# No block for the constants, the last layer's weights in memory of their own, its last product by halves, new orders

**Profiler page.** The page is one execution under the profiler, slowest core; times in us unless marked ns, Lnnn a source line. Parts: engine busy times, 40 slices in busy tenths (PEclk is TensorE's granted clock), DMA queues, the critical chain, the costliest instruction groups (busy, mean ns, idle before and its releaser), DMA issues. The chain is left out here.

```text
span 273.6 us, 5106 instructions; the slowest of 8 cores (270.6 to 273.6 us)
## 1 busy us (share of the span) xinstructions
PE 256.5 (94%) x1716; PEld 211.8 (77%) x1716; DVE 176.7 (65%) x331; ACT 185.0 (68%) x499; POOL 163.1 (60%) x178
## 2 busy tenths in 40 slices
PE   5789999999998888889999999999999999997995
PEld 5556775489948767778988898899899898896873
DVE  0397897949455455856585756754595484977654
ACT  2068889888855448898876857686858868566320
POOL 1104745675885539898696897677914874041460
PEclk9999999999999999999999999999999999999799
DMA  3979900000000650364356353253039022385002
GB/s 94 289 234 302 338 17 1 2 0 2 0 2 2 174 212 8 119 217 158 116 162 224 88 183 115 68 204 115 1 83 291 16 77 79 94 188 178 1 2 77
DMA packets 9529, 31.02 MB, mean 113 GB/s; under 512 B 1568, under 2 KB 1824, under 8 KB 9504
## 3 DMA queue, kind: packets, MB, share of 16 engines
q1 hardware_dynamic: 9216, 30.17, 35.4%
q10 hardware_dynamic: 288, 0.52, 0.7%
HBM read 30.17 MB, written 0.52 MB: 112 GB/s over the span
## 5 line engine op out<-in xcount | busy, mean ns | idle before, releaser
L1031 POOL TENSOR_TENSOR l_wkq<-raw_kq,l_wkq 128x768 fp32r<-128x768 f32 x32 | 60.8, 1911 | 4.1 <-ACT l_wkq L878 4.1
L1056 POOL TENSOR_TENSOR p_norm<-p_exp,prec 128x512 f32<-128x512 f32 x16 | 17.4, 1090 | 20.2 <-DVE prec L1299 14.5
L1385 PE MATMUL tqp<-l_wo,oT 128*128 128x512 f32 x64 | 26.6, 416 | 0.1
L878 ACT ACTIVATE l_wkq<-raw_kq 128x768 fp32r<-128x768 f32 x32 | 26.3, 847 | 0.2
L1385 PE MATMUL op<-l_wkq,latent_t 128*128 128x512 f32 x64 | 26.1, 408 | 0.2 <-DVE qs L1284 0.2
L1387 PE MATMUL tqp<-l_wo,oT 128*128 128x512 f32 x64 | 25.8, 403 | 0.0
L1386 PE MATMUL tqp<-l_wo,oT 128*128 128x512 f32 x64 | 25.8, 403 | 0.0
L1386 PE MATMUL op<-l_wkq,latent_t 128*128 128x512 f32 x64 | 25.2, 393 | 0.0
L1387 PE MATMUL op<-l_wkq,latent_t 128*128 128x512 f32 x64 | 25.2, 393 | 0.0
L933 ACT ACTIVATE p_exp<-kp,bias 128x128 f32<-128x128 f32 x64 | 22.6, 369 | 1.7 <-DVE bias L1292 1.2
L991 POOL TENSOR_TENSOR qn<-qn,qrec 128x1024 f32<-128x1024 f32 x8 | 15.1, 1902 | 9.9 <-DVE qrec L1137 9.9
(11 more groups left out here) (253 smaller groups left out, 791.2 us busy)
## 6 DMA issues: line engine op xcount, KB each, us to landing
raw_kq<-in_l_w SPq DMA_DIRECT2D x16, 768.0 KB, 5.8
raw_kv<-in_l_w SPq DMA_DIRECT2D x8, 512.0 KB, 14.5
obuf<-in_l_w SPq DMA_DIRECT2D x8, 512.0 KB, 4.3
raw_wo<-in_l_w SPq DMA_DIRECT2D x8, 512.0 KB, 5.0
raw_kq<-in_f_wq SPq DMA_DIRECT2D x3, 256.0 KB, 9.0
raw_kq<-in_f_sc SPq DMA_DIRECT2D x3, 256.0 KB, 9.7
cn<-in_ctx SPq DMA_DIRECT2D x2, 256.0 KB, 6.8
xres<-in_x SPq DMA_DIRECT2D x2, 256.0 KB, 7.7
```

The lines of the kernel that those rows point to most:

```text
L878: nc.scalar.activation(kq(group, 0, q * KQ_PIECE, KQ_PIECE), raw_piece(raw_kq, q, KQ_PIECE), ACT.Copy).then_inc(S["kq_high"], 1)
L1031: nc.gpsimd.tensor_tensor(kq(group, 1, q * KQ_PIECE, KQ_PIECE), raw_piece(raw_kq, q, KQ_PIECE), plain(kq(group, 0, q * KQ_PIECE, KQ_PIECE) ...
L1056: nc.gpsimd.tensor_tensor(pn[:], pe_[:], spread(prec[:], P), ALU.mult).then_inc(S["p_normed"], 1)
L1385: nc.tensor.matmul(out, stationary[0], moving[0], start=first, stop=False)
```

**Starting point.**

- time, median of 3 (range): 274.21 us (274.10 to 275.68)
- span of the profiled execution, slowest core (7): 273.6 us
- PE busy, 1716 matmuls: 256.5 us (94%)
- DVE, ACT, POOL busy: 176.7, 185.0, 163.1 us
- read from HBM: 30.17 MB, mean 112 GB/s
- spans of cores 0, 1, 3, 4, 5, 6 (clock 0.999 to 1.000): 270.9, 272.0, 270.9, 270.9, 272.4, 270.6 us
- spans of cores 2 and 7 (both clock 0.994): 273.3, 273.6 us

**Task.**

```python
x = x + linear_attention(layernorm(x), ctx)     # 8 heads of 64, softmax over features (q), over tokens (k)
x = x + lora_ffn(layernorm(x))                  # router of 8 heads, rank 16, 512 -> 512
# grouped attention: 32 query heads, 8 key/value heads of 128, keys from ctx and x (64 + 64 rows a batch)
q = rms_norm(z @ Wq); k = rms_norm(kv @ Wk); v = kv @ Wv
x = x + softmax(q @ k.T / sqrt(128)) @ v @ Wo
# last layer: 512 x 512 integers and a scale for each 32 inputs
W = (w_q - 128.0) * scales
x = x + layernorm(x) @ W.T
```

**Patch.** The constants' memsets move from a block of their own into GpSimd's part of the main block; whoever needs them waits for a semaphore. The last layer's weights get memory of their own (all but one quarter, which takes a buffer of the layer before), and all eight transfers are issued with group 5 of the attention. The last product of the second pair is made in two halves of 256 columns, in two banks, each with its own addition and store. All four engines get new orders; in them f1_weight:0 to 3 stand among the steps of the attention and column_sums stand around output_project:14. The number of products is unchanged but for the twelve that become twice twelve half as wide.

```diff
             for group in range(1, L1_KV + 1):
...
+                if group == F1_GROUP:
+                    sp.wait_ge(S["zt_done"], HP)
+                    for c in range(HC):
+                        load_f1(c)
                 if group >= 2:
                     for h in range(2):
                         sp.wait_ge(S["wo_low"], PIECES * (group - 2) + (h + 1) * PIECES // 2)
                         load_o(sp, S, raw_wo, w_d, group - 1, h)
-                        if group == L1_KV and h == 0:
-
-                            sp.wait_ge(S["kq_low"], PIECES * L1_KV)
-                            for c in range(HC - 1):
-                                load_f1(c)
-            sp.wait_ge(S["wo_low"], PIECES * (L1_KV - 1) + PIECES // 2)
-            load_f1(HC - 1)
-            for k in range(HP):
-                sp.wait_ge(S["out_ready"], k + 1)
-                sp.dma_start(out[k * P:(k + 1) * P, :], pair_of(xres, k)).then_inc(S["stored"], 16)
+            for n, (k, half) in enumerate(((0, None), (1, 0), (1, 1))):
+                sp.wait_ge(S["out_ready"], n + 1)
+                sp.dma_start(out[k * P:(k + 1) * P, columns(half)], pair_of(xres, k)[:, columns(half)]).then_inc(
+                    S["stored"], 16)
...
             def f1_high(c):
                 act.wait_ge(S["w_made"], c + 1)
-                if c == 0:
-
-                    act.wait_ge(S["q_done"], HP * (L1_KV - 1))
-                nc.scalar.activation(f1_w[0][:, c, :], f1_loaded[c][0], ACT.Copy).then_inc(S["w_high1"], 1)
+                nc.scalar.activation(f1_w[0][c], f1_weights[c], ACT.Copy).then_inc(S["w_high1"], 1)
...
         @block.gpsimd
         def _(pool):
+            nc.gpsimd.memset(ident[:], 0.0).then_inc(S["const_made"], 1)
...
-        with nc.Block() as block:
-            @block.gpsimd
-            def _(pool):
...
-                nc.gpsimd.affine_select(out=ident[:], in_=ident[:], compare_op=ALU.not_equal, fill=1.0, base=0,
-                                        pattern=[[-1, P]], channel_multiplier=1).then_inc(made, 1)
-                pool.wait_ge(made, 2)
...
 PE_ORDER (end)
-    output_project:13 attend:14 transpose_probs:15 output_project:14 attend:15 column_sums:0 column_sums:1
-    transpose_u:0 output_project:15 column_sums:2 column_sums:3 transpose_u:1 last_ffn:0 last_ffn:1
+    output_project:12 attend:13 transpose_probs:14 scores:15 output_project:13 attend:14 column_sums:0
+    transpose_probs:15 column_sums:1 output_project:14 attend:15 column_sums:2 transpose_u:0 column_sums:3
+    output_project:15 last_ffn:0 transpose_u:1 last_ffn:1.0 last_ffn:1.1
 ACT_ORDER (end, before)
-    wo_high:7.1 probs_high:13 exp_scores:14 copy_queries:15 copy_keys:15 attended_high:13 probs_high:14 wo_high:7.2
-    wo_high:7.3 exp_scores:15 attended_high:14 probs_high:15 f1_high:0 f1_high:1 attended_high:15 f1_high:2
-    f1_high:3 u_high:0 u_high:1
```

More of the change, by code:

```diff
@@ L44 @@
 WARM_PRODUCTS = 15
-LAG = 3
+F1_GROUP = 5
 ATTENTION_STEPS = L1_KV * HP
@@ L59 @@
[L59 to L68, removed]
@@ new lines @@
+    project_q:0.1 context_project:0.0 context_project:0.1 transpose_k:0.1.0 project_k:0.2 project_q:0.2
+    transpose_k:0.1.1 context_keys:0 transpose_q:0.0.0 transpose_q:0.0.1 context_project:1.0 context_project:1.1
+    transpose_k:0.2.0 transpose_k:0.2.1 project_k:0.3 project_q:0.3 context:0.1 context:0.2 transpose_q:0.1.0
+    transpose_q:0.1.1 project_k:1.0 transpose_k:0.3.0 transpose_k:0.3.1 project_q:1.0 transpose_q:0.2.0
+    context_keys:1 transpose_q:0.2.1 context:0.3 project_k:1.1 transpose_k:1.0.0 transpose_k:1.0.1 mix:0
@@ new lines @@
+    transpose_q:0.3.0 transpose_q:0.3.1 project_q:1.1 project_k:1.2 output:0 context:1.0 transpose_k:1.1.0
+    project_q:1.2 project_k:1.3 context_project:2.0 transpose_k:1.1.1 transpose_q:1.0.0 context_project:2.1
+    transpose_q:1.0.1 sum_squares:0 transpose_k:1.2.0 project_q:1.3 context:1.1 context_keys:2 transpose_k:1.2.1
+    transpose_q:1.1.0 context_project:3.0 widen_norm:0 context_project:3.1 transpose_q:1.1.1 context_project:4.0
+    transpose_k:1.3.0 transpose_k:1.3.1 context_project:4.1 transpose_y:0 context:1.2 context:1.3 router_and_low:0
@@ new lines @@
+    context_keys:3 transpose_q:1.2.0 transpose_q:1.2.1 mix:1 transpose_q:1.3.0 transpose_low:0 transpose_q:1.3.1
+    ffn_output:0 output:1 transpose_z:0 sum_squares:1 context_project:5.0 context_project:5.1 widen_norm:1
+    context_keys:4 context_project:6.0 context_project:6.1 transpose_y:1 context_keys:5 router_and_low:1 queries:0
+    transpose_low:1 ffn_output:1 context_project:7.0 context_project:7.1 transpose_z:1 keys_values:0 queries:1
+    transpose_keys:0 transpose_queries:0 keys_values:1 context_keys:6 context_keys:7 scores:0 transpose_keys:1
@@ new lines @@
+    keys_values:2 queries:2 transpose_queries:1 transpose_probs:0 keys_values:3 scores:1 attend:0 transpose_keys:2
+    queries:3 transpose_queries:2 output_project:0 scores:2 transpose_probs:1 keys_values:4 queries:4 attend:1
+    transpose_queries:3 transpose_keys:3 transpose_probs:2 keys_values:5 scores:3 queries:5 attend:2
+    transpose_keys:4 transpose_queries:4 output_project:1 keys_values:6 transpose_keys:5 scores:4 queries:6
+    keys_values:7 transpose_queries:5 transpose_keys:6 transpose_probs:3 output_project:2 transpose_queries:6
@@ L92 @@
[L92 to L101, removed]
@@ L122 @@
-    wo_high:7.1 probs_high:13 exp_scores:14 copy_queries:15 copy_keys:15 attended_high:13 probs_high:14 wo_high:7.2
-    wo_high:7.3 exp_scores:15 attended_high:14 probs_high:15 f1_high:0 f1_high:1 attended_high:15 f1_high:2
-    f1_high:3 u_high:0 u_high:1
+    exp_k:0.0.0 exp_k:0.0.1 copy_k:0.0.0 scale_value_output copy_k:0.0.1 exp_q:0.0 exp_k:0.1.0 exp_k:0.1.1
+    context_evacuate:0 exp_q:0.1 copy_k:0.1.0 copy_k:0.1.1 context_keys:0 copy_q:0.0.0 copy_q:0.0.1 weights:2
+    exp_k:0.2.0 exp_k:0.2.1 exp_q:0.2 kq_high:0.0 copy_k:0.2.0 copy_k:0.2.1 context_evacuate:1 exp_k:0.3.0
@@ new lines @@
+    exp_k:0.3.1 context_high copy_q:0.1.0 copy_q:0.1.1 exp_q:0.3 copy_k:0.3.0 copy_k:0.3.1 exp_k:1.0.0 exp_k:1.0.1
+    context_keys:1 copy_q:0.2.0 copy_g:0 copy_q:0.2.1 copy_k:1.0.0 copy_k:1.0.1 exp_k:1.1.0 exp_k:1.1.1 copy_q:0.3.0
+    copy_q:0.3.1 kq_high:0.1 exp_k:1.2.0 exp_q:1.0 exp_q:1.1 square:0 store_output:0 exp_k:1.2.1 copy_k:1.1.0
+    weights:3 exp_k:1.3.0 exp_k:1.3.1 copy_k:1.1.1 copy_q:1.0.0 context_evacuate:2 weights:4 copy_q:1.0.1
+    copy_k:1.2.0 context_keys:2 widen:0 exp_q:1.2 copy_q:1.1.0 copy_k:1.2.1 context_evacuate:3 copy_q:1.1.1
@@ new lines @@
+    exp_q:1.3 kq_high:0.2 copy_k:1.3.0 copy_k:1.3.1 copy_y:0 weights:5 copy_g:1 context_keys:3 router_exp:0
+    copy_q:1.2.0 copy_q:1.2.1 copy_low:0 copy_q:1.3.0 copy_q:1.3.1 context_evacuate:4 square:1 weights:6 z_high:0
+    store_output:1 widen:1 context_keys:4 context_evacuate:5 kq_high:0.3 copy_y:1 context_evacuate:6 weights:7
+    router_exp:1 copy_low:1 context_keys:5 kq_high:1.0 square_queries:0 kq_high:1.1 kq_high:1.2 context_evacuate:7
+    z_high:1 wo_high:0.0 evacuate:0 wo_high:0.1 wo_high:0.2 kq_high:1.3 wo_high:0.3 square_queries:1 copy_keys:0
@@ new lines @@
+    copy_queries:0 evacuate:1 context_keys:6 kq_high:2.0 context_keys:7 exp_scores:0 evacuate:2 kq_high:2.1
+    copy_keys:1 kq_high:2.2 square_queries:2 copy_queries:1 probs_high:0 evacuate:3 attended_high:0 exp_scores:1
+    square_queries:3 kq_high:2.3 copy_keys:2 kq_high:3.0 copy_queries:2 wo_high:1.0 wo_high:1.1 exp_scores:2
+    probs_high:1 evacuate:4 square_queries:4 wo_high:1.2 copy_queries:3 copy_keys:3 wo_high:1.3 probs_high:2
+    attended_high:1 kq_high:3.1 evacuate:5 kq_high:3.2 kq_high:3.3 exp_scores:3 square_queries:5 copy_queries:4
@@ new lines @@
+    copy_keys:4 attended_high:2 evacuate:6 wo_high:2.0 wo_high:2.1 kq_high:4.0 kq_high:4.1 copy_keys:5
+    square_queries:6 exp_scores:4 copy_queries:5 probs_high:3 evacuate:7 wo_high:2.2 wo_high:2.3 kq_high:4.2
+    kq_high:4.3 attended_high:3 copy_keys:6 copy_queries:6 exp_scores:5 square_queries:7 probs_high:4 wo_high:3.0
+    attended_high:4 evacuate:8 wo_high:3.1 kq_high:5.0 kq_high:5.1 kq_high:5.2 probs_high:5 square_queries:8
+    evacuate:9 copy_keys:7 copy_queries:7 wo_high:3.2 kq_high:5.3 copy_keys:8 wo_high:3.3 attended_high:5
@@ L125 @@
+    probs_high:14 wo_high:7.3 exp_scores:15 attended_high:14 probs_high:15 f1_high:3 attended_high:15 u_high:0
+    u_high:1
 """
 POOL_ORDER = """
-    layer_rstd:0 context_root:0 normalise_q:0.0 normalise_q:0.1 weights:2 context_root:1 layer_rstd:1
-    normalise_q:0.2 normalise_q:0.3 kq_low:0.0 kq_low:0.1 kq_low:0.2 normalise_q:1.0 normalise_q:1.1 context_root:2
-    inverse_norm:0 weights:3 weights:4 context_root:3 y_root:0 normalise_q:1.2 normalise_q:1.3 weights:5 weights:6
-    z_root:0 context_root:4 inverse_norm:1 kq_low:0.3 context_root:5 y_root:1 weights:7 z_root:1 context_root:6
@@ L141 @@
-    u_root:0 u_root:1
+    layer_rstd:0 normalise_q:0.0 context_root:0 weights:2 normalise_q:0.1 context_root:1 layer_rstd:1
```

(76 more changed lines are left out.)

166 lines of the change are left out of this document (60 added, 106 removed).

**Estimate beforehand.** TensorE was taken to bound the kernel through nearly all of the attention; gains in its holes, 1.2 + 1.9 + 1.7 + 0.4 = 5.2 us from 274.2, gave 269.0, taken as 269.2 us, range 266.8 to 272.6 us.

**After the run.** New time over old: 1.031, so slower.

The changed kernel is slower: 3.1% over the kernel before (ratio 1.031, 95% interval 1.024 to 1.038), 283.2 and 283.5 us against 274.1 to 276.1 us in four executions of the kernel before. A time is some 2 us longer than the span of the slowest core in the same execution (283.19 us and 281.2 us for the profiled one).

What follows compares the result with a forecast made beforehand.

Steps and rivals of the forecast that it cites:

- the column sums and the second transposition: Column sums move into smaller TensorE holes, but the second transposition stands unhidden between the last two products; counted as nothing.
- The start: At the kernel's start, loads issue earlier without the constants' block, and the first layer moves with them: 1.2 us.
- The hole near 252 us: Near the end, TensorE idles because late output weights delay the normalised probabilities; last-layer loads in group 5 remove it: 1.9 us.
- The clock: Right behind the idle stretch near the end, the clock is granted at 0.79 for 8 us; removing its cause saves 1.7 us.
- The tail: Behind the last product, working by halves shrinks the last addition and store by some 0.4 us.
- The rival: Group 5's eight transfers delay attention weights, TensorE waits mid-attention, its clock falls: about 277 us; slower by over 1%, chance 0.05.

**Why the prediction was wrong.**

The prediction was 269.2 us, in 266.8 to 272.6; the time is 283.2 to 283.5 us.

**The main cause.** The new orders, not the moved loads. With everything else of the change and the step orders of the kernel before, the time is 272.8 us, 1.1% under the kernel before beside it; with the new orders it is 10.5 us more. Of this, 5.4 us is VectorE standing still behind GpSimd: the new orders let VectorE's splits of the output weights begin under GpSimd's splits of the query weights and its normalised probabilities. The 32 splits took 35.7 us instead of 24.6 on one core; with a reduction of the same length in place of 24 of them none was held, and the time fell to 277.9 us (one execution; 1.004 of the kernel before beside it, where the changed kernel has 1.031). The same swap with two holes ahead of the attention filled took 6.1 us off (281.6 to 275.5 us, five and nine executions). Core by core it is the whole loss inside the attention: from its first scores to the end the median core took 167.1 us with the new orders, 161.8 us with the old ones and 161.3 us with the reduction. The reduction wasn't run with the old orders; making VectorE's splits 8 us shorter in all left the kernel before at 0.997 of its time.

What else a core loses, it loses ahead of the attention, whose first scores come 3.0 us later at the median with the new orders. Filling two holes there took another 2.4 us off with the reduction (277.9 to 275.5 us). The last 2.7 us weren't taken away by a run. In that kernel a third hole opens near 98 us on some cores, 2.2 to 3.3 us where it was 0.8 us in the changed kernel, behind a split of GpSimd that waits for its weights, with a clock drop behind it; the four of its cores without a drop end at 267.3 to 268.7 us, under all cores of the kernel with the old orders.

**The step that failed** is the one that wasn't in the sum: the orders were priced at nothing. The prediction said that TensorE bounds the kernel and that only its holes could give time back; of the orders it weighed the column sums and the second transposition and counted nothing, and VectorE (65% busy) and GpSimd (60%) were in no term. The runs showed 10.5 us for the orders, more than the whole forecast gain of 5.2 us. The trace of the kernel before had the sign of it: on core 6 five of VectorE's 32 splits took 1.12 to 1.43 us where the others took 0.66 to 0.69. The Trainium skill, page "SBUF — State Buffer", section "Who interferes with whom", has the rule: a VectorE instruction with two SBUF inputs contends with a GpSimd instruction that reads SBUF, and so does tensor_scalar in a two-port mode, while tensor_reduce doesn't; the later one waits for the whole instruction. The changed kernel's trace agrees in most: the two-input split was held up to 2.40 us, the normalisation (a tensor_scalar from SBUF to SBUF) took 2.03 us instead of 0.55, two-tile instructions on 128x512 with one input in PSUM took 0.70 us at most in 235 cases that began under GpSimd's splits or normalised probabilities, and the reduction of the squares 0.69 us at most in 48. It differs in one point, and there the measurement decides: GpSimd's q_r, which reads 128x4 elements from SBUF and takes 1.0 us, held no split with two SBUF inputs (32 began under it in the kernel before, 0.69 us at most, and 24 of them were through before it ended).

**The start, 1.2 us: right for the structure, lost in the orders.** The prediction gave 1.2 us for issuing the first transfers without the constants' block ahead of them. They are issued 1.34 us earlier, and with the old orders the cores end at 269.3 to 270.7 us instead of 270.6 to 272.4 (those of before without a clock drop). With the new orders the attention's first squares were done at 97.0 us instead of 95.4 on core 6: the gain was gone before the attention began.

**The hole near 252 us, 1.9 us by the late output weights: right for core 7, where 0.8 us came of it.** The prediction read this hole from the slowest core alone. There TensorE stood idle 1.84 us for the normalised probabilities (whose making starts, and doesn't end, at 252.21 us); the same wait was 0.6 and 0.8 us on cores 2 and 5 and under 0.6 us on the five others. With the last layer's loads moved and the old orders it is gone, but a second wait comes out behind it, which seven cores had before. Core 6 of the kernel before, and then core 7 with the old orders (chain of waits):

```profile
250.79 1.80 DVE raw_kq L1343 x3
252.59 1.41 DVE obuf L1343
...
254.22 0.69 DVE pT L1304
254.95 0.39 PE qp L1385
```

```profile
250.66 1.80 DVE f_loaded L1348 x3
252.46 1.38 DVE sq L1348
253.84 0.25 issue
254.09 0.69 DVE pT L1308
254.82 0.38 PE qp L1396
```

Both wait for the four steps that make the last layer's weights and stand ahead of the probabilities' low part in VectorE's order; TensorE's hole is 1.02 us in one and 1.05 us in the other. So core 7 gained 1.84 - 1.05 = 0.8 us, and the cores with no wait for the weights nothing.

**The clock, 1.7 us: right in kind, wrong as a gain.** The prediction took the 1.84 us hole for the cause of the low clock behind it. That drop was core 7's alone; core 2 had one near 12 us and ended at 273.3 us, 0.3 us before core 7, so taking core 7's drop away could save only 0.3 us of the time; six cores had none. In the profiled execution with the old orders no core had one before its last product was through, which fits. But the new orders made holes of 1.4 to 3.3 us on TensorE near 8, 88 and 204 us, and each core had one or two drops (0.988 to 0.994 of full clock over the span, at 1.2 instead of 2.4 GHz while it lasts). The same hole brings one on some cores and not on others.

**The tail, 0.4 us: right sign, too large.** By halves the last addition and store were to shrink. With the old orders, from the end of the last product to the end of the span took 2.67 us instead of 3.27 on core 7, but the half product asks for the low part of its input sooner and TensorE waits 0.49 us for it: 0.1 us is left.

**The rival, the last layer's loads in the way of the attention's weights (277 us):** it named the right side and the wrong main cause. With these loads in the same place and the old orders the kernel was faster than before. With these loads and the last layer's steps moved back under the new orders it took 279.9 us; how much of these 3.4 us is the loads' stays open.

**What to carry to other kernels.**

A new order of steps is a change of its own, and its price can be larger than that of everything that it comes with: before trusting one, list which instructions of VectorE with two SBUF inputs come to lie beside GpSimd's long ones on large tiles, and compare the longest duration of each group with its median. Where one is several times the other, look for the instruction of the other engine that ends just before it. A wait seen on the slowest core should be looked up on a second core before it is priced, and a small hole on TensorE is worth more than its length where the clock falls behind it.

**What the runs showed of the hardware.**

- A VectorE instruction of 128x512 with two SBUF inputs that began under a long GpSimd instruction ended 0.54 to 0.56 us behind it, whatever their overlap (median 0.548 us in the changed kernel's trace, 137 cases). One that began under GpSimd's q_r (128x4 elements, 1.0 us) was not held: 32 cases in the kernel before, 0.68 to 0.69 us.
- A tensor_scalar over every second element (two runs of 256) from SBUF to SBUF took 0.42 us and was held too, up to 1.99 us; it ended 0.29 us behind GpSimd's instruction (median). The strided view didn't free it.
- The same program has cores with and without a clock drop behind the same hole: in the changed kernel the 2.2 us hole near 204 us is on all eight cores and the drop on four. With two holes ahead of the attention filled, cores without a drop ended at 272.1 to 272.8 us and those with one at 277.0 to 277.8 us, their longer hole included.
